# Selective scan layer on one core: dt in PSUM, the directions' sum added by TensorE, loads reordered, first image's weights read from PSUM

### Which function is being tuned?

```python
# layer 0, on every image: nine bilinear samples per pixel, then a 3x3 convolution
off = einsum('nchw,oc->nohw', inputs, w_grid) + b_grid
sampled = bilinear_sample(inputs, px(off), py(off))      # four neighbours, four weights per tap
x = x + conv(sampled, w_conv, stride=3)

# layer 1: conv, group norm, silu, layer norm, in_proj, depthwise conv -> xm (128 channels, L = 16384)
xs = stack([x1, x2, flip(x1), flip(x2)])                 # rows, columns, both backwards
dt = softplus(dt_w @ (x_proj @ xs) + dt_b)
A  = -exp(A_logs)                                        # 128 x 16 states per direction
def step(hst, inp):
    u, d, Bc, Cc = inp
    hst = hst * exp(d[..., None] * A) + (d * u)[..., None] * Bc[:, :, None, :]
    return hst, einsum('bkdn,bkn->bkd', hst, Cc)
yv = out_y[:, 0] + flipped(out_y[:, 2]) + transposed(out_y[:, 1]) + flipped_transposed(out_y[:, 3])
yv = layer_norm(yv) * silu(z);  x = x + (xb + yv @ out_proj_w) + y
```

### What was edited?

Four things are altered. In the scans, ln(1 + e) is written to PSUM (`pf`), dt is finished there and dt*u reads it from there; ScalarE copies dt to SBUF for the decays (`keep_dt`). The previous directions' sum is added by one TensorE multiply with the identity into the PSUM sum, and ScalarE copies the result to SBUF in every direction. The load of that previous sum is issued one pair earlier, and the next-but-one chunk's first projections are both in pair 7. In the first image's gather stage, ScalarE copies the weights to PSUM, VectorE reads them there, and the transposes and copies go in thirds through four one-bank buffers. In the output stage the constants are loaded in another order, with two semaphores, and the load of `base` comes two turns later.

```diff
-                        if p == 6 and x.turn_no:
+                        if p == 5 and x.turn_no:
                             load_prev(x)
...
                 def front_bc(x, part):
                     if part == 0:
-                        apart(pe, "relu_ready", 2 * x.g)
+                        apart(pe, "dt_kept", x.g)
...
+                    if p == BEFORE_LAST and x.turn_no:
+                        wait(pe, f"yprev_loaded{x.slot}", 16 * (x.half - LCH // 2))
+                        last = pe.matmul(py[:, :], ident[:, :], ybuf[:, x.slot, :], start=False, stop=False,
+                                         skip_group_check=True)
                     last.then_inc(s["sum_done"], 1)
...
-                        if later.there and p >= 6:
-                            front_bc(later, p - 6)
+                        if later.there and p == 7:
+                            front_bc(later, 0)
+                            front_bc(later, 1)
...
                 def soft_c(x):
                     wait(act, "soft_steps", 2 * x.g + 1)
-                    act.activation(soft[:, :], soft[:, :], ACT.Ln, bias=1.0).then_inc(s["soft_steps"], 1)
+                    act.activation(pf[:, :], soft[:, :], ACT.Ln, bias=1.0).then_inc(s["soft_steps"], 1)
+
+                def keep_dt(x):
+
+                    wait(act, "dtu_ready", x.g + 1)
+                    act.activation(dt[:, x.slot, :], pf[:, :], ACT.Copy).then_inc(s["dt_kept"], 1)
 
                 def decays(x, p):
 
                     if p == 0:
-                        wait(act, "dt_ready", x.g + 1)
+                        wait(act, "dt_kept", x.g + 1)
...
-                        if p == LAG - 1 and before.there and before.turn_no == 0:
+                        if p == LAG - 1 and before.there:
                             keep_y(before)
...
+                            if p == 6:
+                                keep_dt(coming)
...
                 def finish_dt(x):
                     wait(dve, "soft_steps", 2 * x.g + 2)
-                    dve.tensor_tensor(dt[:, x.slot, :], relu[:, :], soft[:, :], ALU.add).then_inc(s["dt_ready"], 1)
+                    dve.tensor_tensor(pf[:, :], pf[:, :], relu[:, :], ALU.add).then_inc(s["dt_ready"], 1)
 
                 def dt_u(x):
                     apart(dve, "dt_ready", x.g + 1)
-                    dve.tensor_tensor(as_view(dtu[:, x.slot, :], x), as_view(dt[:, x.slot, :], x), view(xm, x),
+                    dve.tensor_tensor(as_view(dtu[:, x.slot, :], x), as_view(pf[:, :], x), view(xm, x),
                                       ALU.mult).then_inc(s["dtu_ready"], 1)
...
-                        if p == LAG - 1 and before.there and before.turn_no:
-                            add_y(before)
                         if coming.there and p == 5:
                             finish_dt(coming)
-                        if coming.there and p == 6:
                             dt_u(coming)
```

The first image's gather stage:

```diff
-                            w = wts[:, bass.ds((R8 * i + r) * 4 * TAPS, 4 * TAPS)]
+                            w = pw[:, q, (r % R4) * 4 * TAPS:(r % R4 + 1) * 4 * TAPS]
+                            if r == q * R4:
+                                after(dve, s["w_ready"], 2 * i + q + 1)
                             dve.tensor_tensor(v, v, w[:, :, None].to_broadcast([P, 4 * TAPS, C]), ALU.mult)\
                                 .then_inc(s["weighted"], 1)
...
+                        of = wts[:, bass.ds((R8 * i + q * R4) * 4 * TAPS, R4 * 4 * TAPS)]
+                        after_apart(act, s["weighted"], R8 * (i - 1) + (q + 1) * R4, s["passed_act"])
+                        act.activation(pw[:, q, 0:R4 * 4 * TAPS], of, ACT.Copy).then_inc(s["w_ready"], 1)
                         for r in range(q * R4, (q + 1) * R4):
-                            after(act, s["turned"], R8 * i + r + R8)
-                            src = ptr[:, r % 2, 0:TAPS * P].rearrange("p (t x) -> p t x", x=P)
-                            act.activation(smp[:, q, :, (r % R4) * P:(r % R4 + 1) * P], src, ACT.Copy)\
-                                .then_inc(s["samples_ready"], 1)
+                            for third in range(3):
+                                n = 3 * r + third
+                                after(act, s["turned"], 3 * R8 * i + n + 3 * R8)
+                                src = ptr[:, n % 4, 0:THIRD * P].rearrange("p (t x) -> p t x", x=P)
+                                to = smp[:, q, third * THIRD:(third + 1) * THIRD, (r % R4) * P:(r % R4 + 1) * P]
+                                act.activation(to, src, ACT.Copy).then_inc(s["samples_ready"], 1)
```

The output stage:

```diff
+                for dst, src in ((cst, io["onorm"]), (avg, io["gn_avg"]), (wo, io["wo"])):
+                    sp.dma_start(dst[:, :], src).then_inc(s["cst_loaded"], 16)
                 load_cols(0)
...
-                for dst, src in ((avg, io["gn_avg"]), (wo, io["wo"]), (cst, io["onorm"]), (avg2, io["grp_avg"]),
-                                 (wb, io["wb"]), (ccst, io["cst"])):
-                    sp.dma_start(dst[:, :], src).then_inc(s["cst_loaded"], 16)
                 load_gate(0)
                 load_old(0)
+                for dst, src in ((wb, io["wb"]), (avg2, io["grp_avg"]), (ccst, io["cst"])):
+                    sp.dma_start(dst[:, :], src).then_inc(s["conv_cst_loaded"], 16)
...
-                    if i == TURNS - 3:
+                    if i == TURNS - 1:
                         for half in range(2):
                             sp.dma_start(base[half * C:(half + 1) * C, :],
...
-                act.wait_ge(s["cst_loaded"], 16 * 6)
+                act.wait_ge(s["cst_loaded"], 16 * 3)
                 squares(0)
```

More of the change, by code:

```diff
@@ L362, in stage_gather_conv @@
         xout = sb("xout", [C, 2, N])
-        ptr = ctx.enter_context(nc.psum_tensor(fresh("b_ptr"), [P, 2, 3 * N], F32))
+        ptr = ctx.enter_context(nc.psum_tensor(fresh("b_ptr"), [P, 4, N], F32))
+        pw = ctx.enter_context(nc.psum_tensor(fresh("b_pw"), [P, 2, N], F32))
         pcv = ctx.enter_context(nc.psum_tensor(fresh("b_pcv"), [P, 2, N], F32))
         names = ("cst_loaded", "now_ready", "weighted", "turned", "samples_ready", "conv_ready", "sum_ready") \
-            + ("xin0", "xin1", "out0", "out1", "passed")
+            + ("xin0", "xin1", "out0", "out1", "passed", "w_ready", "passed_act")
         with phase(nc, *names) as (block, sems):
@@ L369, in stage_gather_conv @@
             gathered = keep["gathered"]
+            THIRD = TAPS // 3
             xin_loaded, stored = sems[7:9], sems[9:11]
@@ L398, in _ @@
                         for r in range(q * R4, (q + 1) * R4):
-                            after_apart(pool, s["turned"], R8 * i + r, s["passed"])
+                            after_apart(pool, s["turned"], 3 * (R8 * i + r + 1) - 1, s["passed"])
                             for tap in range(TAPS):
@@ L431, in _ @@
                 after(pe, s["cst_loaded"], 16)
-                pe.sem_inc(s["turned"], R8 - 1)
+                pe.sem_inc(s["turned"], 3 * R8 - 1)
                 @turns(pe, STEPS)
@@ L438, in _ @@
                             after(pe, s["weighted"], R8 * i + r + 1)
[L439 to L447, removed]
+                            for third in range(3):
+                                n = 3 * r + third
+                                after(pe, s["samples_ready"], 3 * R8 * i + n + 1)
+                                for tap in range(third * THIRD, (third + 1) * THIRD):
+                                    for col in range(2):
+                                        at = tap * PATCH + col * P
+                                        to = (tap % THIRD) * P
+                                        last = pe.matmul(ptr[:, n % 4, to:to + P], g[:, r, at:at + P],
+                                                         ident[:, :], start=(col == 0), stop=(col == 1),
+                                                         is_transpose=True)
+                                last.then_inc(s["turned"], 1)
+                        after(pe, s["samples_ready"], 3 * (R8 * i + (q + 1) * R4) + 4)
                         after(pe, s["sum_ready"], 2 * i)
@@ L455, in _ @@
             def _(act):
-                act.sem_inc(s["samples_ready"], 2)
+                act.sem_inc(s["samples_ready"], 4)
                 @turns(act, STEPS)
@@ L860, in stage_scans @@
     SKIP = 5
+    BEFORE_LAST = PAIRS - 2
     ident, sel = keep["ident"], keep["sel"][:, 0:32]
@@ L895, in stage_scans @@
         names = ("bc_steps", "parts_steps", "dtp_ready", "soft_steps",
-                 "relu_ready", "dt_ready", "dtu_ready", "b_ready", "crow_ready", "da_ready", "dbu_ready",
+                 "relu_ready", "dt_ready", "dt_kept", "dtu_ready", "b_ready", "crow_ready", "da_ready", "dbu_ready",
                  "scan_done", "hc_ready", "sum_done", "y_ready", "passed", "skip_ready",
@@ L1288, in _ @@
                 soft_c(one)
+                keep_dt(one)
                 decays(one, 0)
                 chunks(act, body)
```

(9 more changed lines are left out.)

### Where does the old version spend its time?

The page is one execution under the profiler, slowest core; times in us unless marked ns, Lnnn a source line. Parts: engine busy times, 40 slices in busy tenths (PEclk is TensorE's granted clock), DMA queues, the critical chain, the costliest instruction groups (busy, mean ns, idle before and its releaser), DMA issues. The chain is left out here.

```text
span 38204.0 us, 599791 instructions
## 1 busy us (share of the span) xinstructions
PE 26852.8 (70%) x136872; PEld 17958.9 (47%) x136872; DVE 34045.3 (89%) x32935; ACT 26033.4 (68%) x62708; POOL 29493.2 (77%) x17524
## 2 busy tenths in 40 slices
PE   4477777677767777677767777667777677766666
PEld 3345554455535555354543555445554455534443
DVE  2279997999979999699997999889997999979999
ACT  0058885688848888488874888668885688845554
POOL 6659995799939999299983999659994799936665
PEclk7689988898888988889888898888888898887777
DMA  3346664566645666466654666556664566644444
GB/s 108 93 147 193 197 198 149 179 195 197 198 136 190 196 196 199 134 191 196 197 188 143 192 197 198 173 157 193 196 198 143 185 195 196 198 129 154 159 161 155
DMA packets 3067301, 6684.44 MB, mean 175 GB/s; under 512 B 645626, under 2 KB 1424348, under 8 KB 3058532
## 3 DMA queue, kind: packets, MB, share of 16 engines
q1 hardware_dynamic: 2624228, 5467.96, 44.1%
q0 software_dynamic: 442368, 1208.55, 11.3%
HBM read 6049.07 MB, written 625.80 MB: 175 GB/s over the span
## 5 line engine op out<-in xcount | busy, mean ns | idle before, releaser
L1391 POOL TENSOR_TENSOR f_hc<-f_hs,f_hc 128x1024 f32<-128x1024 f32 x8192 | 19702.5, 2405 | 1893.6 <-DVE f_hs L1317 1777.0
L1317 DVE TENSOR_TENSOR_SCAN f_hs<-f_da,f_hs,f_pb 128x512 f32<-128x512 f32 x15872 | 19693.8, 1262 | 0.0
L1219 ACT ACTIVATE f_da<-f_dt,aneg 128x512 f32<-128x512 f32 x16384 | 10923.6, 714 | 5082.8 <-DVE f_hs L1317 5048.1
L1078 PE MATMUL f_pb<-f_parts,sel 96*128 96x512 bf16 x16384 | 6719.7, 426 | 8125.2 <-DVE f_hs L1317 7982.5
L1334 DVE TENSOR_TENSOR f_pb<-f_pb,f_dtu 128x1024 f32<-128x1024 f32 x8192 | 9869.2, 1205 | 428.3 <-PE f_pb L1078 427.5
L1379 POOL DMA_INDIRECT f_g<-table,f_now x8064 | 8439.9, 1047 | 2281.8 <-issue 1186.2
L1089 PE MATMUL f_py<-ident,f_hc 128*128 128x128 f32 x65536 | 9904.3, 301 | 239.1 <-DVE f_ybuf L1324 205.3
L1089 PEld LDWEIGHTS f_py<-ident,f_hc 128*128 128x128 f32 x65536 | 8832.8, 157 | 1313.7 <-issue 654.5
L1238 ACT ACTIVATE f_g<-f_g,f_wrow 128x64 f32<-128x64 f32 x32256 | 8384.2, 334 | 0.0
L1078 PEld LDWEIGHTS f_pb<-f_parts,sel 96*128 96x128 bf16 x16384 | 1616.1, 101 | 12145.3 <-DVE f_hs L1317 11739.0
L1115 PE MATMUL f_pcv<-f_smp,f_wc 128*64 128x128 f32 x16128 | 3059.7, 341 | 29.6 <-ACT f_smp L1246 29.1
(11 more groups left out here) (193 smaller groups left out, 20268.7 us busy)
## 6 DMA issues: line engine op xcount, KB each, us to landing
f_hc<-crows SPq DMA_DIRECT2D x8192, 512.0 KB, 3.9
ysum<-f_ybuf SPq DMA_DIRECT2D x1024, 256.0 KB, 4.1
f_ybuf<-ysum SPq DMA_DIRECT2D x768, 256.0 KB, 4.2
f_g<-table,f_now POOLq DMA_INDIRECT x8064
table<-a_rows SPq DMA_DIRECT2D x32, 2112.0 KB, 15.5
gatebuf<-e_gate SPq DMA_DIRECT2D x256, 256.0 KB, 2.1
h_sm<-ysum SPq DMA_DIRECT2D x224, 256.0 KB, 3.0
h_gate<-gatebuf SPq DMA_DIRECT2D x224, 256.0 KB, 2.9
```

The lines of the kernel that those rows point to most:

```text
L1078: last = pe.matmul(pb[:, 2 * (p % 2) + j, :], sel[:, n:n + 1].to_broadcast([96, P]), parts[:, x.slot, :], start=True, stop=True)
L1219: act.activation(da[:, n % 4, :], dt[:, x.slot, :], ACT.Exp, scale=keep["aneg"][:, x.k * DST + n:x.k * DST + n + 1])\
L1317: dve.tensor_tensor_scan(turn(hs[:, n, :], x), turn(da[:, at, :], x), turn(pb[:, at, :], x), 0.0 if begins else hs[:, n, last_col:last_col ...
L1391: pool.tensor_tensor(hc[:, p, :], hs[:, 2 * p:2 * p + 2, :].rearrange("p a b -> p (a b)"), hc[:, p, :], ALU.mult).then_inc(s["hc_ready"], 1)
```

### How fast was the old version?

| what | value |
|---|---|
| time, median of 3 runs | 38213.5 us (38212.32 to 38214.61) |
| profiled execution | 38205.82 us, its span 38204.0 us |
| DVE busy | 34045.3 us (89%) |
| POOL busy | 29493.2 us (77%) |
| PE busy | 26852.8 us (70%) |
| ACT busy | 26033.4 us (68%) |
| mean granted TensorE clock | 0.857 |

### Faster or slower?

New time over old: 0.9755, so faster.

The changed kernel takes 37275.21 us (37268.69 to 37282.6) against 38213.46 us: a ratio of 0.9755, interval 0.9738 to 0.9771. The profiled execution has a span of 37280.8 us. The forecast was 37300 us.

A forecast was written before the change was run, and what follows sets the result against it. It took VectorE, busy almost without a gap in the scans, to bound the kernel, with GpSimd a possible floor. 508 + 200 + 200 + 80 - 80, about 910 us, gave 37300 us, range 37000 to 37650.

The forecast's parts named there:

- 508 us for the add taken off VectorE: Scans: the previous directions' sum leaves VectorE, 768 passes, and what leaves VectorE should leave the span; 508 us gained.
- 200 us for two passes that read one operand from PSUM: Scans, dt and dt*u: 0.1 to 0.2 us for each of 2048 passes where GpSimd gets in the way; about 200 us.
- 200 us in the first image's gathers: First image's gather stage, bounded by GpSimd: issues no longer slowed by VectorE's SBUF multiply, 128 rows x 1.6 us, some 200 us.
- 80 us in the output stage: Output stage: ScalarE waits for constants not yet needed, 168.7 us; some 100 come back, less what the later base load leaves open.
- 80 us for ScalarE: Scans: ScalarE's added copies, about 1.2 us a chunk, mostly hide in its waits; 80 us charged for late decays.
- read as time lost to GpSimd: Scans, dt*u: 859 ns on average against 661 ns for the pass reading PSUM, taken as GpSimd getting in the way.
- The route to "slower": Scans: VectorE waits for ScalarE at every chunk's turn, some 1200 us lost against 910 gained, 38500 us; slower 0.04.

### Why the prediction held in total, and where it failed

The time was forecast at 37300 us and is 37275 us. The forecast summed 508 us for the add taken off VectorE, 200 us for two passes that read one operand from PSUM, 200 us in the first image's gathers and 80 us in the output stage, less 80 us for ScalarE. The runs give 436, -56, 189 and 132 us, nothing for ScalarE, and 223 us for the order of TensorE's work, which the forecast did not have. The gather stage and the add were sized about right. That the total came out is luck: 256 us missing on the two passes stand against the 223 us.

**The main cause is the add of the previous directions' sum, gone from VectorE.** With the add alone put back on VectorE the changed kernel's scans take 436 us longer (37705 us in all). The 508 us were a little too much: they were the passes' busy time, 661 ns each, while VectorE starts its next instruction 0.58 us after such a pass, so 768 x 0.58 = 445 us is what leaves. Alone, on the kernel before, the same edit gave only 334 us of scans. Measured from scan to scan, the place where the add had stood gave 440 us there too, but the places where dt and dt*u stand took 171 us back: the pass for dt, with both operands in SBUF, went from 774 to 930 ns.

**The step that failed is "0.1 to 0.2 us for each of 2048 passes, about 200 us in all".** (The product is 205 to 410 us, so the sum took the lower end.) With dt in PSUM added to the other order of TensorE's work, the scans took 56 us more and not 200 less; each ratio's interval reaches some 63 us to either side, so zero is not excluded, but a gain of 200 us is. The mechanism exists, for one of the passes: with ScalarE's ln(1+e) back in SBUF, so that the dt pass reads both operands there, that pass goes from 669 to 949 ns and the kernel from 37275 to 37570 us, and only beside gathers. The second pass gained nothing, 859 ns before and 880 after. Its mean was read as time lost to GpSimd, but it hid two sorts of direction. Windows over this pass alone in the kernel before: second and third direction of the fourth image, then the second direction of the last image, which has no gathers beside it (busy time, count, clock, DMA share, GB/s):

```profile
17200.00:17900.00 700.00, 23.99 (x23) 0.93 0.63 196
18200.00:18900.00 700.00, 14.53 (x22) 0.86 0.61 196
...
35300.00:36100.00 800.00, 26.96 (x27) 0.78 0.47 158
```

That is 1.04 us where xm is read in columns and 0.66 us where it is read in rows. Without gathers the columns still take 1.00 us, so GpSimd's gathers are not the reason, and the first sort stays so with dt in PSUM (24.52 us for 23 passes in a window of the kernel after).

And moving dt*u directly behind the pass it depends on costs what the operand gained. The waits list of VectorE after the change:

```profile
DVE f_dtu L1333 <- DVE f_pf L1329: 287.5, 896, 0.4
```

With the dt pass one scan earlier, and nothing else changed, the kernel takes 36977 us, 298 us less. The diff showed this: two dependent passes side by side. The prediction read it as a change of operands alone.

The last image shows the price bare, since no gathers run beside its scans: its first direction, with no add to lose, went from 29.34 to 29.92 us a chunk. From the starts in both traces 0.34 us of it is the place of dt and dt*u (0.37 to 0.47 us in the other directions), and 0.26 us is a new wait between scan 0 and scan 1. There the B rows of pair 1 queue behind the projection of pair 7, which begins 1.2 us ahead of scan 0. The order of the projections alone does not make this wait: with it the projection begins 2.1 us ahead of scan 0 in that direction, and the wait is absent. It comes with the dt part, which no run took to pieces; one piece is that dt*u no longer stands between the scans 13 and 14.

**What it did not have at all is the order of TensorE's work.** Both halves of the projection in pair 7, on the kernel before, shorten it by 218 us (0.9942, 0.9926 to 0.9959), and VectorE's wait for the B rows falls from 427.5 to 149.9 us. In one chunk of the kernel before TensorE had waited 1.51 us in the last pair and 1.91 us across the turn to the next chunk, its granted clock was 0.74 over the first pair, and the B rows came 1.03 us late; after, the waits are 1.39 and 1.13 us, and the clock is 1.00 there. That the order does it is shown by that run; that it works through the clock rests on counts of chunks: at 1.2 GHz for over half of the first pair in 68 of 84 chunks before and in 2 with the new order, in the direction that gained most. No run held the order and changed the clock alone. The Trainium skill, in "TensorE: Matmul & The Clock Gate", section "HAM oscillation — how this bites in real kernels", describes a loop whose waits bring the half clock back each round; the trace agrees in kind, with eight transposes at 1.78 us behind the wait and 1.04 us otherwise.

The order did not take the whole wait. Counted from the starts of the scans, the late B rows cost 474 us more before than after. The order alone takes 316 us of them, and another 160 us go with the dt part, nearly all where xm is read in columns: in the second direction the count at 1.2 GHz went from 69 to 45 with the order alone and to 11 of 84 with the whole change. Reading both operands of the dt pass from SBUF brought next to nothing of the wait back (92.5 to 102.5 us), so it is not the operands of that pass; which other piece of the dt part it is stays open.

**The gather stage** came as forecast: 189 us, and with only its weights read from SBUF again (and the output stage's loads put back) the time to the first scan is 207 us longer, so the weights in PSUM carry all of it. The Trainium skill, in "SBUF — State Buffer", section "Who interferes with whom", says that a VectorE instruction with two SBUF inputs contends with a GpSimd instruction that reads SBUF, and one with at most one does not. The trace agrees: an issue takes 2.53 us under the multiply with both inputs in SBUF and 0.95 us with one in PSUM. The same section infers that such a pass leaves the writing of descriptors alone; the indirect gather's issue here is held up all the same, and the measurement decides.

**The output stage** gave more than the 80 us: 132 us between the two kernels, 149 us when its loads were put back in their old order (together with the weights of the gather stage, whose time is counted apart).

**ScalarE cost nothing that shows.** 80 us were charged; no wait of VectorE for a decay stands in its list of waits. The route to "slower", ScalarE as the engine VectorE waits for, did not appear: beside gathers it still waits 76.8 us in 900 us for scans.

So the scans gained 603 us: 223 by the order, then -56 by dt in PSUM, then 436 by the sum. These are steps from kernel to kernel, so they add up by themselves; in another order they come out otherwise, as the sum's 334 us alone show. Measured from scan to scan, the -56 us are 160 us less of late B rows, 46 us more between scan 0 and scan 1, 194 us more in the places of dt and dt*u, and the rest elsewhere. In the 194 us the shorter dt pass (873 to 670 ns, 208 us in all) is already counted, so standing directly in front of dt*u costs, as an estimate, some 400 us.

### What carries over to other kernels?

When an operation moves in a saturated engine's program, price both what it reads and what stands in front of it: a pass directly behind its producer cost 0.36 to 0.49 us a chunk here where no gathers ran, and one independent instruction between them gave it back. Price a removed pass by the spacing of starts, not by its busy time. Split a mean by direction or shape before putting its excess down to contention, and look at what TensorE does just ahead of the place where its output comes late.

### What did the runs show of the hardware?

- A VectorE pass of 128x512 and the one that reads its output stand 0.89 to 1.02 us apart, start to start (means by direction); with an instruction between them that needs neither, the first takes 0.60 us of the engine.
- A VectorE multiply of 128x512 takes 1.04 us where its SBUF operand is read in columns (512 bytes apart) and 0.66 us where it is read in rows. Without gathers beside it the columns still take 1.00 us.
- A multiply of 2304 columns with both operands in SBUF stretches a GpSimd gather issue from 0.95 to 2.47 us; with the weights in PSUM the issues stay at 0.94 to 0.95 us, and the multiply takes 2.55 us in both.
- The same contention costs both sides: with one VectorE pass per chunk that reads both operands from SBUF, that pass went from 669 to 949 ns on average, 286 us over its 1024 instances, and GpSimd's issue from 980 to 1012 ns, 252 us over 8064. In the last image, without gathers, the pass stays at 674 ns, and GpSimd's multiply goes from 2367 to 2411 ns.
